# Retention attention and top-2 expert layer on one core: the attention state stored as 32x32 blocks

### What does this kernel compute?

```python
# x: (4, 1024, 256); 16 heads of 16; 8 experts, top 2, hidden 1024; all float32
def _L0_attn_ref(x, W_q, W_k, W_v, W_o, gn_weight, gn_bias):
    gammas = 1.0 - 2.0 ** (-5.0 - jnp.arange(h, dtype=jnp.float32))
    q, k, v = ((x @ W.T).reshape(b, t, h, dh) for W in (W_q, W_k, W_v))
    decay = jnp.where(diff >= 0, gammas[:, None, None] ** pow_, 0.0)   # diff = i - j
    attn = jnp.einsum('bihd,bjhd->bhij', q, k) * decay[None] / sqrt(dh)
    y = jnp.einsum('bhij,bjhd->bihd', attn, v)
    yn = (y - mean) / jnp.sqrt(var + EPS)      # mean, var over tokens and head columns
    return (yn.reshape(b, t, dm) * gn_weight + gn_bias) @ W_o.T

def _L0_ffn_ref(x, gate_w, gate_b, w1, b1, w2, b2):
    # softmax gate, top 2 of 8 experts; each expert: relu(x w1 + b1) w2 + b2
    ...
xn = _layernorm(x)
return x + _L0_attn_ref(xn, ...) + _L0_ffn_ref(xn, ...)
```

### What was edited?

The state is kept as 32x32 blocks, each holding a pair of heads: 128 partitions hold four pairs, and each half has 32 columns instead of 128. `state_sums` makes eight matmuls with 32 stationary and 32 moving columns, each into a column group of its own, where there were two with 128 and 128. `across` makes eight matmuls on 32x32 tiles with 128 moving columns, where there were two with a 128x128 stationary matrix. `state_sum` and `new_state` on VectorE work on 64 columns instead of 256, and the decay table shrinks alike. The waits of `across` now stand ahead of the last key transpose of the following chunk.

```diff
--- before.py
+++ after.py
@@ -66,7 +66,9 @@
     local = (i % P) // DH
     tab_q = gam[head][None, :] ** (i[:, None] - 64.0) / np.sqrt(DH)
     same = local[:, None] == local[None, :]
-    decay = np.stack([same * (gam[c * HP + local] ** P)[:, None] for c in range(KC)], 1)
+    in_pair = (i % QR) // DH
+    own = in_pair[:, None] == (np.arange(QR) // DH)[None, :]
+    decay = np.stack([own * (gam[c * HP + local] ** P)[:, None] for c in range(KC)], 1)
     keep = np.ones((P, NT + 1))
     keep[:, ::CB] = 0.0
     cols = {
@@ -209,13 +211,13 @@
         v_pad = ff(2, H * 2 * DH)
         kq_t = ff(2, 2, KC * P)
         q_diag = ff(2, KC, QH * P)
-        state_f = ff(KC, P)
-        state_t = ff(KC, P)
-
-        def v_own(par, c=None):
-            pairs = H // QH if c is None else HP // QH
-            return bass.AP(v_pad.tensor, v_pad[:, par, (c or 0) * HP * 2 * DH:(c or 0) * HP * 2 * DH + 1].offset,
-                           [list(v_pad.ap[0]), [QH * 2 * DH, pairs], [3 * DH, QH], [1, DH]])
+        state_f = ff(KC, QR)
+        state_t = ff(KC, QR)
+
+        def v_own(par, pair=None):
+            at = (pair or 0) * QH * 2 * DH
+            return bass.AP(v_pad.tensor, v_pad[:, par, at:at + 1].offset,
+                           [list(v_pad.ap[0]), [QH * 2 * DH, H // QH if pair is None else 1], [3 * DH, QH], [1, DH]])
 
         y_stats = sb("y_stats", [P, KC, NT, 6])
         ff.at = 0
@@ -703,11 +705,19 @@
                         last = pe.transpose(ps[:, par, (k * SJ + j) * P:(k * SJ + j + 1) * P], xs[:, par, j, k * P:(k + 1) * P], ident)
                 last.then_inc(s["xst_psum"], 1)
 
+            def across_ready(n):
+                pe.wait_ge(s["st_f"], n + 1)
+                pe.wait_ge(s["q_t"], n + 1)
+
+                wait(pe, s["y_t"], n)
+
             def key_transposes(n, par):
                 pe.wait_ge(s["k_f"], n + 1)
 
                 wait(pe, s["st_t"], n - 1)
                 for c in range(KC):
+                    if c == KC - 1 and within(n - 1, NT):
+                        across_ready(n - 1)
                     last = pe.transpose(ps[:, 6, c * P:(c + 1) * P], kq_f[:, par, c * P:(c + 1) * P], ident)
                 last.then_inc(s["kt_psum"], 1)
 
@@ -733,13 +743,11 @@
                             last.then_inc(s["s_psum"], 1)
 
             def across(n, par):
-                pe.wait_ge(s["st_f"], n + 1)
-                pe.wait_ge(s["q_t"], n + 1)
-
-                wait(pe, s["y_t"], n)
                 for c in range(KC):
-                    last = pe.matmul(ps[:, 7, c * P:(c + 1) * P], state_f[:, c], kq_t[:, par, 1, c * P:(c + 1) * P],
-                                     start=(c == 0), stop=False, skip_group_check=True)
+                    for g in range(NB):
+                        rows = slice(g * QR, (g + 1) * QR)
+                        last = pe.matmul(ps[rows, 7, c * P:(c + 1) * P], state_f[rows, c], kq_t[rows, par, 1, c * P:(c + 1) * P],
+                                         start=(c == 0), stop=False, skip_group_check=True)
                 last.then_inc(s["across_done"], 1)
 
             def inside(n, par):
@@ -761,8 +769,10 @@
 
                 pe.wait_ge(s["k_t"], min(n + 2, NT) if isinstance(n, int) else n + 2)
                 for c in range(KC):
-                    last = pe.matmul(ps[:, 6, 256 + c * P:256 + (c + 1) * P], kq_f[:, par, c * P:(c + 1) * P], v_own(par, c),
-                                     start=(c == 0), stop=(c == KC - 1), skip_group_check=True)
+                    for g in range(NB):
+                        rows = slice(g * QR, (g + 1) * QR)
+                        last = pe.matmul(ps[rows, 6, 256 + c * QR:256 + (c + 1) * QR], kq_f[:, par, c * P + g * QR:c * P + (g + 1) * QR],
+                                         v_own(par, c * NB + g), start=(c == 0), stop=(c == KC - 1), skip_group_check=True)
                 last.then_inc(s["u_psum"], 1)
 
             def chunk(i, par):
@@ -770,6 +780,8 @@
                     query_projection(i + 1, 1 - par)
                 if within(i + 1, NT):
                     key_transposes(i + 1, 1 - par)
+                if isinstance(i, int) and i == NT - 1:
+                    across_ready(i)
                 if within(i, NT):
                     across(i, par)
                 if within(i + 2, NT):
@@ -1056,7 +1068,7 @@
             def state_sum(m):
                 dve.wait_ge(s["u_psum"], m + 1)
                 dve.wait_ge(s["st_f"], m + 1)
-                V.tensor_tensor(state_t, ps[:, 6, 256:512].rearrange("p (c i) -> p c i", c=KC), state_f, ALU.add).then_inc(s["st_t"], 1)
+                V.tensor_tensor(state_t, ps[:, 6, 256:256 + KC * QR].rearrange("p (c i) -> p c i", c=KC), state_f, ALU.add).then_inc(s["st_t"], 1)
 
             def new_state(m):
                 dve.wait_ge(s["st_t"], m + 1)
```

### What did one profiled run look like?

The page is one execution under the profiler, slowest core; times in us unless marked ns, Lnnn a source line. Parts: engine busy times, 40 slices in busy tenths (PEclk is TensorE's granted clock), DMA queues, the critical chain, the costliest instruction groups (busy, mean ns, idle before and its releaser), DMA issues.

```text
span 794.0 us, 20048 instructions
## 1 busy us (share of the span) xinstructions
PE 736.4 (93%) x6588; PEld 680.5 (86%) x6588; DVE 586.2 (74%) x1025; ACT 500.3 (63%) x881; POOL 277.4 (35%) x223
## 2 busy tenths in 40 slices
PE   2948999999999888999999999999999999999967
PEld 1426778888887678999999999999999999999957
DVE  5776767777777677778788778787788788778645
ACT  3832333333333466877877877877877877877780
POOL 0013333333334003453443453443543543543420
PEclk9977999999999899999999999999999999999988
DMA  9994333333334377687887888888787878886249
GB/s 289 373 352 151 110 106 100 106 106 100 100 100 126 109 267 224 171 252 206 233 253 216 227 251 223 219 249 223 222 247 206 239 253 194 246 254 174 34 105 333
DMA packets 89047, 157.85 MB, mean 199 GB/s; under 512 B 26496, under 2 KB 66560, under 8 KB 78976
## 3 DMA queue, kind: packets, MB, share of 16 engines
q1 hardware_dynamic: 74720, 138.87, 53.0%
q0 software_dynamic: 14304, 18.69, 14.3%
HBM read 111.67 MB, written 37.37 MB: 188 GB/s over the span
## 4 chain that ended last, share of the span: by engine, by line
PE 86%; DVE 5%; issue 4%; DMA 2%; ACT 2%; POOL 0%; SPq 0%; POOLq 0%; ACTq 0%; DVEq 0%
PE ps L825 28%; PE ps L623 26%; PE ps L679 7%; PE ps L730 6%; PE ps L692 3%; PE ps L753 3%; PE ps L717 2%; PE ps L703 2%; PE ps L877 2%; PE ps L741 2%; PE ps L641 1%; PE ps L764 1%; PE ps L711 1%; DMA xn<-x 1%; ACT arena_f L515 1%
## 5 line engine op out<-in xcount | busy, mean ns | idle before, releaser
L825 PE MATMUL ps<-arena_r 128*128 128x256 f32 x1872 | 233.9, 285 | 4.7 <-DVE arena_r L1114 3.9
L825 PEld LDWEIGHTS ps<-arena_r 128*128 128x128 f32 x1872 | 230.2, 194 | 5.0 <-issue 5.0
L623 PE MATMUL ps<-arena_r 128*128 128x256 f32 x1872 | 233.8, 284 | 0.0
L623 PEld LDWEIGHTS ps<-arena_r 128*128 128x128 f32 x1872 | 226.8, 192 | 0.0
L426 POOL TENSOR_TENSOR fence_out<-eps_col 128x1 f32<-128x1 f32 x39 | 78.7, 2019 | 286.9 <-DVE arena_f L1127 286.9
L480 ACT ACTIVATE arena_r<-arena_f 128x2048 fp32r<-128x2048 f32 x78 | 145.4, 1920 | 4.7 <-DMA arena_f<-w 4.7
L428 POOL DMA_INDIRECT sum_rows<-arena_f,pair_slot x78 | 123.2, 1580 | 18.0 <-issue 15.3
L562 ACT ACTIVATE arena_f<-ps,arena_f 128x256 f32<-128x256 f32 x156 | 65.4, 472 | 90.4 <-PE ps L825 77.6
L1143 DVE TENSOR_TENSOR arena_r<-arena_f,arena_r 128x2048 fp32r<-128x2048 f32 x39 | 89.4, 2293 | 34.7 <-ACT arena_r L480 34.7
L1053 DVE TENSOR_TENSOR arena_f<-ps,cst 128x512 f32<-128x512 f32 x128 | 84.7, 684 | 16.7 <-PE ps L730 16.7
L1155 DVE TENSOR_TENSOR arena_r<-arena_f,arena_r 128x512 fp32r<-128x512 f32 x78 | 56.0, 718 | 54.3 <-ACT arena_r L570 52.6
(11 more groups left out here) (132 smaller groups left out, 849.7 us busy)
## 6 DMA issues: line engine op xcount, KB each, us to landing
arena_f<-w SPq DMA_DIRECT2D x78, 1024.0 KB
xs_rows<-spare_rows SPq DMA_DIRECT2D x39, 258.0 KB, 3.6
arena_f<-xs_rows SPq DMA_DIRECT2D x39, 258.0 KB, 3.8
pair_chunk<-xn SPq DMA_DIRECT2D x32, 256.0 KB, 2.5
arena_f<-b SPq DMA_DIRECT2D x39, 128.0 KB, 4.0
xn<-x SPq DMA_DIRECT2D x8, 512.0 KB, 8.8
x_chunk<-xn SPq DMA_DIRECT2D x32, 128.0 KB
arena_f<-sum_rows SPq DMA_DIRECT2D x8, 512.0 KB, 7.6
```

The lines of the kernel that those rows point to most:

```text
L623: last = pe.matmul(out_ap, lhs(a), rhs(b), start=start and n == 0, stop=stop and n == 2, **kw)
L825: last = pe.matmul(ps[:, 2 + hp, o * SLOT:(o + 1) * SLOT], w1_r[par][:, a, at:at + P], xs_r[:, b, k * SLOT:(k + 1) * SLOT], start=(m == 0 ...
```

### How fast was the old version?

| | before |
|---|---|
| median of 3 runs | 798.11 us |
| lowest, highest | 790.9, 798.65 us |
| the profiled execution's own time | 795.85 us |
| its span in the trace | 794.0 us |
| mean granted TensorE clock | 0.973 |
| TensorE busy, weight loads | 736.4 us (93%), 680.5 us (86%) |
| VectorE busy | 586.2 us (74%) |
| ScalarE busy | 500.3 us (63%) |
| GpSimd busy | 277.4 us (35%) |

### What did the forecast say?

The prediction took one loop through TensorE, VectorE and ScalarE in the attention stage as the bound. Its terms summed to 0 to +0.1 us a chunk over 32 chunks, about +1 us: 799 us, range 787 to 809.

### Faster or slower?

Change in run time: +3.2%.

| | before | after |
|---|---|---|
| median of 10 runs | 797.51 us | 822.74 us |
| lowest, highest | 790.9, 801.35 us | 818.76, 825.78 us |
| span of the profiled execution | 794.0 us | 822.0 us |
| mean granted TensorE clock | 0.973 | 0.967 |
| mean time of a chunk (scores to next scores), chunks within 140 to 260 us | 6.53 us | 7.52 us |

The ratio is 1.0325 (95% interval 1.0291 to 1.0359): the kernel became 3.3% slower. Between the first matmul of `inside` in chunk 4 and in chunk 27, 23 chunks, the two traces take 150.78 and 173.54 us. These 22.8 us are most of the 28.0 us between the spans; 1.6 us lie in the four chunks ahead, 0.5 us behind, 0.5 us on the way to the experts and 2.6 us in the expert stage and the end.

What follows compares the result with a forecast made beforehand.

Steps and rivals of the forecast that it cites:

- What bounds the stage: Attention stage: one loop of scores, projection, three VectorE steps, query transposes, diagonal copies and next scores sets the time.
- VectorE's saving: VectorE's two state lines at 64 columns: about 0.2 us less each, 0.4 us a chunk, buying nothing.
- The moved waits: Waits moved between the key transposes: for work done more than 2 us earlier, so they cost nothing.
- The price of the small matmuls: State term on TensorE: 16 records at 34 ns, about 0.54 us against 0.44 us, 0.10 us more, reaching the loop.
- the strongest way to a faster kernel: Query transposes' release to the copies: 0.3 us earlier through short tiles, kernel 788 us; faster by over 1%: chance 0.2.
- The slower tail: State term: row-group records at 45 ns, +0.29 us a chunk, 807 us; slower by over 1%: chance 0.22.

### Why was the prediction wrong?

**The main cause.** The kernel took 822.74 us instead of 797.51 us because the state term's eight small-tile matmuls stand ahead of the query transposes, and with them there TensorE's releases, from the state term's to the sums', come 1.1 to 2.0 us after the modelled ends of the work, in every chunk looked at (140 to 260 us). ScalarE's diagonal copies, and through them the next scores, wait for the query transposes' release. With the state term alone put back to two full-array matmuls the kernel took 798.76 us; with it alone tiled, and nothing else changed but the place of three waits, 821.12 us (the kernel before took 796.06 us beside these two). With all of the change kept and the eight matmuls moved behind the transposes and sums it took 799.87 us, against 796.9 us.

**What bounds the stage: right, but for who lets the query transposes go.** The prediction put the time on one loop: scores, projection, three VectorE steps, query transposes, diagonal copies, next scores. In the kernel before the query transposes' weight load starts 0.05 us after the last of these VectorE steps ends, in every chunk from 140 to 260 us. In the kernel after it starts 0.23 us after it: there TensorE's own order, with the state term in it, comes last. From one start of the scores to the next a chunk of the kernel before (203.67 us on) takes 6.67 us and one of the kernel after (207.03 us on) 7.64 us. Of these 0.97 us the query transposes, which start 0.30 us later (4.79 us after the scores start, before 4.49 us), make one part; from their start to the copies' start it takes 1.88 us instead of 1.21 us, 0.67 us more; from the copies to the scores it is 0.97 us in both. In the kernel before (L717 the query transposes, L515 the copies):

```profile
208.17 0.43 PE L717 MATMUL ps<-cst,arena_f 128*128 128x128 f32 x2
...
209.37 0.84 ACT L515 ACTIVATE arena_f<-ps,cst 128x256 f32<-128x256 f32 x2 [1.19 <-PE ps L717]
```

Chunks differ, as some releases of the kernel before are prompt: over 140 to 260 us the mean from the transposes' start to the copies' went from 0.89 us to 1.76 us.

**VectorE's saving is worth nothing: right.** The addition to the state and its multiplication by the decay table went from 425 and 477 ns to 225 and 276 ns, 0.20 us each, as estimated. The kernel that keeps this saving and the column-group sums, but has the full-array state term, takes 1.0033 times the time before.

**The moved waits are free: right.** The kernel with the full-array state term has them too, and its chunks take 6.40 us against 6.53 us before.

**The price of the small matmuls: the step that failed.** The prediction priced the state term by what its records take to issue: 16 at 34 ns, 0.54 us where there were 0.44 us, so 0.10 us more in each chunk. The issue did take 0.57 us (first weight load of the state term at 210.98 us, of the x transposes at 211.55 us), and with the gap ahead of it and the later start behind it the transposes started 0.30 us later instead of 0.10 us. But it does not go by the record: with two of the eight matmuls left the same stretch still took 0.55 us, and that kernel ran in 799.57 us, so this part alone shows no loss. What the price left out is the late release of the transposes behind the eight, 0.67 us a chunk in the pair above, which no row of busy time holds. In the trace it shows as an engine that is let go long after the modelled end of what it waits for.

**The sign was there to be read before.** The prediction noticed that the query transposes' release reached the copies 0.67 us after their modelled end, and made it the strongest way to a faster kernel: shorter matmuls behind it might let it through earlier. It looks like the same hold, with no state-term tiles: the kernel before has 16 small matmuls in `inside` close behind the transposes and sums. That `inside` caused it there was not tried, and in 4 of 15 chunks the release was prompt all the same. With eight small matmuls ahead of them the release came 1.34 us late instead of 0.65 us (medians). The prediction had the place right and the direction wrong.

**The slower tail: right way, too small, and for another reason.** It expected 807 us, 0.29 us more in each chunk, if records on row groups cost 45 ns each. The transposes did start 0.30 us later, which is luck: the records started four at a time within 21 ns and all 16 within 0.37 us, so they did not cost that. Contracting all 128 rows instead of 32 left the kernel at 819.93 us, and using one row group at 822.39 us, so row groups play no part. The page "TensorEngine Tiling (Array Packing)" of the Trainium skill says under Gotcha 1 that different row tiles cannot access the same PSUM bank at one time; the runs here are no test of that rule, but show that it is not what costs the time.

**Is it the change of tile size?** The page "TensorEngine Tiling (Array Packing)" of the Trainium skill says under Key Properties that a change of tiling mode drains TensorE. The traces agree that something is paid at a change: weight loads idle 0.16 us ahead of the state term and 0.20 us behind it, with two 32x32 matmuls and with eight alike. That is not the hold. With two left between the same full-array transposes, the changes of mode are as many as with eight, yet the state term is released 0.01 us behind its modelled end and the kernel takes 799.57 us. The loss needs more than these two.

**Is it the number of instructions?** Only together with the place. When the state term is released, 60 to 62 later records (29 to 31 matmul records and 31 weight loads) have been issued behind it, and in the chunk of the kernel after that starts at 207.03 us TensorE has issued no matmul for 0.71 us (212.87 to 213.58 us). The page "TensorE: Matmul & The Clock Gate" of the Trainium skill gives TensorE an engine queue 64 deep (in the paragraph on engine queue depths); these counts agree with work that piles up to about that depth and then stops the issue. That the stop follows from the hold, and is not its origin, is argued and not shown: in the kernel before releases are held by 0.6 to 0.8 us with only 28 to 44 records behind them, and the same number of instructions with the state term behind the transposes runs a chunk in 6.43 us. But in the chunk above three of the late releases (213.589, 213.632, 213.674 us) each come 4 ns ahead of the start of a matmul record of `inside` (213.593, 213.636, 213.678 us), and the trace does not say which of the two lets the other go.

**What stays open.** The runs show where the hold starts and what has to stand where for it to hurt. They do not show what in TensorE delays the releases, nor why eight small matmuls bring it and two do not; the two wrote one column group and the eight four, so it can be the number of either. It is also open why the kernel with the state term moved takes 1.0042 times the time before, although its chunks are 0.10 us shorter. In the profiled executions 23 chunks take 149.2 us against 150.8 us, while the first four chunks are longer by 8.5 us and the expert stage by 3.1 us. But that execution, with 805.03 us, was 5 us above its kernel's median, and the first four chunks took anything from 28.0 to 34.2 us in the other traces, so one trace does not settle it.

### What carries over to other kernels?

In this kernel small-tile matmuls were not paid by their issue time alone: eight of them held back the releases of what stood behind them, and the same eight moved behind the transposes did no harm. So try to put them behind the matmuls for which another engine waits in the loop that sets the time, not ahead of them. Before adding such a run, compare the start of each waiting engine with the modelled end of the matmul that it waits for; where it comes well over the 0.1 us late that prompt releases show here, releases may already be held there. And make such a change in parts: here the part that saved VectorE's time bought nothing, and the part that tiled the state term cost 25 us.

### What did the runs show of the hardware?

- The release of a finished group of matmuls can come 1.7 to 2.0 us after its modelled end when eight small-tile float32 matmuls (16 records) on four column groups make up the group and full-array transposes follow without a pause. With two such matmuls on one column group it was 0.01 us. With the same eight behind the transposes, straight ahead of `inside`, it was 0.04 to 0.47 us.
- Held releases come out in order and can be 42 to 43 ns apart (213.589, 213.632, 213.674 us), even where the work behind each is two full-array transposes that start 0.11 us apart.
- Within such a group the rows contracted do not matter for this: 32 rows in four row groups, 32 rows in one, and all 128 rows gave chunks of 7.51 to 7.53 us.
- Going from full-array transposes to small tiles and back cost the same issue time for two small matmuls as for eight: 0.92 and 0.94 us from the key to the x transposes, against 0.61 us with two full-array matmuls between them.
